# Causal attention heads: one mask product of 384 columns at the head of each score bank

**Trace summary.** One profiled execution on the slowest core, in us unless ns is written; L12 is line 12 of the kernel. 1 busy time (PEld: TensorE's weight loads), 2 busy tenths in 40 slices (PEclk: granted clock), 3 DMA queues, 4 the chain that ended last, 5 costly groups with the idle time before them and its releaser, 6 DMA issues. The chain is left out here.

```text
span 763.8 us, 16933 instructions; the slowest of 8 cores (749.8 to 763.8 us)
## 1 busy us (share of the span) xinstructions
PE 643.7 (84%) x6120; PEld 399.6 (52%) x6120; DVE 596.4 (78%) x1222; ACT 472.1 (62%) x981; POOL 437.1 (57%) x509
## 2 busy tenths in 40 slices
PE   9206679999999999999999999997746888995994
PEld 6206246565656565666665666655423444442553
DVE  3997579998998989898989898976698767332445
ACT  2020478889797879797979797976327554332320
POOL 4000798887979797979797969791043444210000
PEclk9758799999999999999999999998757778556898
DMA  6600201010600061025103410103400000000000
GB/s 147 199 0 0 57 1 50 11 41 26 168 25 27 25 168 47 5 59 135 50 1 92 101 51 2 50 2 101 116 1 2 1 1 3 1 1 1 0 1 14
DMA packets 34388, 34.04 MB, mean 45 GB/s; under 512 B 6529, under 2 KB 26754, under 8 KB 34306
## 3 DMA queue, kind: packets, MB, share of 16 engines
q1 hardware_dynamic: 33584, 32.62, 16.0%
q10 hardware_dynamic: 722, 0.35, 0.3%
HBM read 21.68 MB, written 0.26 MB: 29 GB/s over the span
## 5 line engine op out<-in xcount | busy, mean ns | idle before, releaser
L672 POOL TENSOR_TENSOR stack_t<-stack_qc,stack_sinq 128x256 f32<-128x256 f32 x192 | 146.4, 784 | 49.6 <-ACT stack_qc L701 49.6
L666 POOL TENSOR_TENSOR stack_rn<-stack_ss,all_neg_half 128x8 f32<-128x8 f32 x96 | 162.0, 1688 | 12.6 <-DVE stack_ss L875 12.6
L764 PE MATMUL stack_q_ps<-early_wqk,stack_XT 128*128 128x512 f32 x192 | 106.1, 639 | 1.6 <-DVE stack_qk L894 1.6
L716 ACT COPY early_QT<-stack_tr_ps 64x256 f32<-64x256 f32 x192 | 70.7, 368 | 44.1 <-PE stack_tr_ps L776 39.0
L875 DVE TENSOR_REDUCE stack_ss<-stack_sq 128x8 f32<-128x512 f32 x96 | 65.0, 677 | 8.6 <-ACT stack_sq L697 8.6
L697 ACT ACTIVATE stack_sq<-stack_q_ps 128x512 f32<-128x512 f32 x96 | 58.3, 607 | 19.9 <-PE stack_q_ps L764 19.8
L776 PEld LDWEIGHTS stack_tr_ps<-all_first_ident,stack_qk 128*128 128x128 f32 x384 | 44.7, 143 | 48.2 <-DVE stack_qk L894 29.3
L776 PE MATMUL stack_tr_ps<-all_first_ident,stack_qk 128*128 128x128 f32 x384 | 61.0, 282 | 8.7 <-DVE stack_qk L894 8.4
L677 POOL TENSOR_TENSOR stack_t<-stack_t 128x512 f32<-128x512 f32 x48 | 61.0, 1271 | 2.1 <-DVE stack_t L883 0.3
L701 ACT COPY stack_qc<-stack_q_ps 128x512 f32<-128x512 f32 x96 | 57.2, 596 | 3.0 <-PE stack_q_ps L764 1.4
L730 ACT COPY early_PT<-stack_s_ps 64x512 f32<-64x512 f32 x96 | 55.7, 580 | 3.7 <-PE stack_s_ps L796 2.7
(11 more groups left out here) (308 smaller groups left out, 1507.7 us busy)
## 6 DMA issues: line engine op xcount, KB each, us to landing
stack_V<-stack_V SPq DMA_DIRECT2D x24, 384.0 KB, 3.4
early_wqk<-in_wqkv SPq DMA_DIRECT2D x12, 512.0 KB, 6.5
early_wv<-in_wqkv SPq DMA_DIRECT2D x6, 512.0 KB, 9.1
early_wo<-in_wo SPq DMA_DIRECT2D x6, 512.0 KB, 9.7
early_w<-in_w SPq DMA_DIRECT2D x6, 341.0 KB, 9.2
stack_V<-stack_V SPq DMA_DIRECT2D x24, 64.0 KB, 3.2
early_w<-in_w SPq DMA_DIRECT2D x6, 192.0 KB, 7.1
early_wqk<-in_moe_w_g SPq DMA_DIRECT2D x1, 1024.0 KB, 9.4
```

Source lines behind the costliest of these rows:

```text
L666: pool.tensor_tensor(rn[:, n, :], ss[:, n, :], neg_half[:, 0:8], ALU.pow).then_inc(rn_made.sem, 1)
L672: last = pool.tensor_tensor(o, x, s, ALU.mult)
L716: copy(QT[rows, 2 * g:2 * g + 2, 4 * t:4 * t + 4, h, :], tr_ps[rows, 0:2, :].rearrange("p c (w x) -> p c w x", x=W))
L764: mm(bank(i, step, n)[:], hT(n % 2), wqk[:, p, n // 2].rearrange("p c n -> p (c n)"), start=True, stop=True) \
```

**Starting point.**

| what | value |
|---|---|
| time, median of 3 runs | 755.92 us |
| the profiled execution: its time | 765.79 us |
| its span on the slowest core (core 3) | 763.8 us |
| spans of the eight cores | 749.8, 752.8, 754.9, 763.8, 749.9, 752.1, 752.2, 749.9 us |
| mean granted TensorE clock of the eight cores | 0.910, 0.911, 0.890, 0.879, 0.910, 0.913, 0.909, 0.906 |
| busy on core 3: TensorE products, VectorE, ScalarE, GpSimd | 84%, 78%, 62%, 57% |
| mask products of `s` (L1348), 128 x 128 | 64, 11.3 us busy |
| mask products of `sT` (L1372), 128 x 128 | 64, 11.1 us busy |

**Reference program.**

```python
scores = jnp.einsum('bhqd,bhkd->bhqk', q, k) / np.sqrt(HD)     # HD = 8, H = 16, 256 tokens
causal = jnp.tril(jnp.ones((s, s), dtype=bool))
scores = jnp.where(causal[None, None], scores, jnp.finfo(scores.dtype).min)
attn = jax.nn.softmax(scores, axis=-1)
ctx = jnp.einsum('bhqk,bhkd->bqhd', attn, v).reshape(b, s, H * HD)
attn_out = ctx @ Wo
```

**Modification.** In causal turns each of the two score banks of a pair now opens with one product of 384 columns that writes the mask (zeros where nothing is masked) over the whole bank in use. All products in row halves then add to it and follow one another, with no full-array product between them. The table of the mask is laid out for that, in two sets of three blocks of 128 columns. In `s` the second half of the tokens lies right behind the first, at columns 128 to 383, and the reductions read it there. The turns without a mask keep their products. The table `AT`, which sets the order of all steps, has new numbers in all four turns.

```diff
-    s_ps = [banks["q"][1 + e][:].rearrange("p (t k) -> p t k", t=HALVES) for e in range(2)]
+    s_ps = [banks["q"][1 + e][:] for e in range(2)]
...
+            for e in range(2) if causal else ():
+                mm(s_ps[e][:, 0:3 * P], identb[:], mask[:, 0, :], start=True, stop=False, skip_group_check=True)
             for t in range(HALVES):
                 own = slice(t * P, (t + 1) * P)
-                keys = P * (t + 1) if causal else T
+                keys = slice(P * t, P * (2 * t + 1)) if causal else slice(T * t, T * (t + 1))
                 for e in range(2):
                     rows = slice(ROWS * e, ROWS * (e + 1))
-                    last = mm(s_ps[e][:, t, 0:keys], pair_qk[rows, n, own], pair_qk[rows, n, T:T + keys], start=True, stop=not causal,
-                              skip_group_check=True, tile_position=(ROWS * e, 0))
-                for e in range(2) if causal else ():
-                    last = mm(s_ps[e][:, t, own], identb[:], mask[:, t, own], start=False, stop=True, skip_group_check=True)
+                    last = mm(s_ps[e][:, keys], pair_qk[rows, n, own], pair_qk[rows, n, T:T + keys.stop - keys.start], start=not causal,
+                              stop=t == HALVES - 1 or not causal, skip_group_check=True, tile_position=(ROWS * e, 0))
             last.then_inc(s_made.sem, 1)
...
+            for e in range(2) if causal else ():
+                mm(sT_ps[e][:, 0:3 * P], identb[:], mask[:, 1, :], start=True, stop=False, skip_group_check=True)
             for c in range(HALVES):
-                first, own = P * c if causal else 0, slice(c * P, (c + 1) * P)
+                first = P * c if causal else 0
                 for e in range(2):
                     rows = slice(ROWS * e, ROWS * (e + 1))
                     mm(sT_ps[e][:, c * T:(c + 1) * T - first], pair_qk[rows, n, T + c * P:T + (c + 1) * P], pair_qk[rows, n, first:T],
-                       start=True, stop=False, skip_group_check=True, tile_position=(ROWS * e, 0))
-                for e in range(2) if causal else ():
-                    mm(sT_ps[e][:, c * T:c * T + P], mask[:, c, own], identb[:], start=False, stop=False, skip_group_check=True)
+                       start=not causal, stop=False, skip_group_check=True, tile_position=(ROWS * e, 0))
                 for e in range(2):
                     rows = slice(ROWS * e, ROWS * (e + 1))
                     last = mm(sT_ps[e][:, c * T:(c + 1) * T - first], chosen[rows, 2 * (n % 2) + e, :], topT[rows, g % 2, first:T],
-                              start=False, stop=True, skip_group_check=True, tile_position=(ROWS * e, 0))
+                              start=False, stop=c == HALVES - 1 or not causal, skip_group_check=True, tile_position=(ROWS * e, 0))
...
-                red(own[:, 0:1], s[:, 0, 0:P], op=ALU.max, axis=X_AXIS, negate=True)
-                red(own[:, 1:2], s[:, 1, :], op=ALU.max, axis=X_AXIS, negate=True).then_inc(top_made.sem, 1)
+                red(own[:, 0:1], s[:, 0:P], op=ALU.max, axis=X_AXIS, negate=True)
+                red(own[:, 1:2], s[:, P:3 * P], op=ALU.max, axis=X_AXIS, negate=True).then_inc(top_made.sem, 1)
...
-            "causal": own("causal", [HALVES, T], BF16), "chosen": own("chosen", [4, P], BF16)}
+            "causal": own("causal", [2, 3 * P], BF16), "chosen": own("chosen", [4, P], BF16)}
...
+    see, free = np.where(t[None, :P] <= t[:P, None], 0.0, MASKED), np.zeros((P, P))
+    a["causal"] = np.concatenate([see, free, see, see.T, free, see.T], 1).astype(ml_dtypes.bfloat16)
```

More of the change, by code:

```diff
@@ L1053, in head_attention @@
         "wflip": ((441.57,), (476.61,)),
[L1054 to L1067, removed]
+        "result": ((440.797,), (480.55,)),
+        "x": ((442.223,), (481.01,), (527.88,), (558.87,)),
+        "xT": ((453.62,), (488.42,), (531.22,), (561.69,)),
@@ new lines, in head_attention @@
+        "xTkeep": ((455.355,), (489.3,), (531.29,), (561.76,)),
+        "qkv": ((455.57, 463.185), (490.87, 493.6), (532.86, 534.04), (563.33, 564.83)),
+        "x1": ((451.183,), (484.3,)),
+        "xh": ((453.067,), (487.59,), (530.42,), (560.89,)),
+        "qkvk": ((454.95, 463.065), (492.62, 497.16), (533.26, 535.11), (563.73, 565.53)),
+        "rad": ((456.833,), (489.63,)),
+        "rope": ((458.717, 465.692, 466.925, 468.157, 469.9), (494.67, 497.8, 498.89, 501.78, 503.47), (533.7, 535.7), (564.83, 565.97)),
@@ L1068, in head_attention @@
+        "r0": ((444.99,), (482.42,)),
+        "r1": ((454.3,), (485.71,), (528.54,), (559.53,)),
+        "v": ((472.983,), (513.49,), (535.55,), (589.99,)),
+        "last": ((473.917,), (506.65,)),
         "qk": (
[4 rows of a table removed]
[4 rows of a table added]
         ),
         "s": (
[4 rows of a table removed]
[4 rows of a table added]
         ),
         "topT": (
[L1081 to L1084, removed]
+            (490.37, 494.64, 500.48, 508.48),
+            (521.42, 525.26, 533.36, 539.13),
+            (551.22, 557.66, 564.69, 576.29),
+            (580.95, 585.67, 591.76, 596.05),
@@ L1085, in head_attention @@
         ),
         "sT": (
[4 rows of a table removed]
-        ),
[L1092 to L1096, removed]
[4 rows of a table added]
+        ),
+        "pv": (
+            (498.37, 505.1, 510.41, 516.44),
+            (528.55, 535.01, 539.27, 548.52),
+            (559.39, 569.13, 575.49, 582.34),
+            (592.72, 597.05, 599.65, 603.23),
+        ),
@@ L1097, in head_attention @@
+        "o": ((518.19, 520.23), (550.29, 551.8), (586.67, 589.09), (604.69, 606.02)),
+        "att": ((522.15,), (553.17,), (591.51,), (607.35,)),
+        "y": ((523.23,), (554.13,), (594.78,), (608.31,)),
+        "splita": ((475.35,), (508.29,), (537.11,), (566.76,)),
         "top": (
[4 rows of a table removed]
-        ),
[L1103 to L1106, removed]
[4 rows of a table added]
+        ),
@@ L1107, in head_attention @@
+        "ok": ((519.16, 521.2), (550.85, 552.18), (587.05, 589.47), (605.07, 606.4)),
+        "yk": ((523.55,), (554.51,), (595.1,), (608.63,)),
+        "xdone": ((527.34,), (558.33,)),
+        "root": ((471.61,), (504.96,)),
         "keep": (
[4 rows of a table removed]
[4 rows of a table added]
         ),
         "topkeep": (
[L1114 to L1117, removed]
+            (490.3, 494.58, 500.88, 508.4),
+            (521.34, 525.39, 533.57, 539.05),
+            (551.47, 559.05, 565.49, 576.21),
+            (581.75, 585.59, 592.98, 597.85),
@@ L1118, in head_attention @@
         ),
         "exp": (
[4 rows of a table removed]
[4 rows of a table added]
         ),
         "okeep": (
[L1126 to L1129, removed]
-        ),
-        "attk": ((520.58,), (550.95,), (588.72,), (606.54,)),
-        "splitb": ((474.46,), (506.2,), (536.42,), (563.62,)),
+            (501.86, 509.38, 511.49, 517.18),
+            (533.95, 536.09, 545.71, 549.26),
+            (562.76, 569.93, 580.12, 582.86),
@@ L1133, in head_attention @@
+            (595.58, 598.23, 600.45, 603.75),
+        ),
+        "attk": ((522.31,), (553.21,), (591.55,), (607.39,)),
+        "splitb": ((474.46,), (507.81,), (538.2,), (566.28,)),
         "topsplit": (
[L1134 to L1137, removed]
+            (487.18, 492.21, 496.75, 506.05),
+            (518.75, 522.83, 530.01, 536.7),
+            (548.79, 554.07, 561.59, 573.54),
+            (578.44, 583.24, 588.8, 593.62),
@@ L1138, in head_attention @@
         ),
-        "r2": ((523.74,), (554.1,)),
+        "r2": ((525.46,), (556.42,)),
         "cleared": ((420.72, 453.01),),
@@ L1522, in dve_step @@
             if causal:
-                red(own[:, 0:1], s[:, 0, 0:P], op=ALU.max, axis=X_AXIS, negate=True)
-                red(own[:, 1:2], s[:, 1, :], op=ALU.max, axis=X_AXIS, negate=True).then_inc(top_made.sem, 1)
+                red(own[:, 0:1], s[:, 0:P], op=ALU.max, axis=X_AXIS, negate=True)
+                red(own[:, 1:2], s[:, P:3 * P], op=ALU.max, axis=X_AXIS, negate=True).then_inc(top_made.sem, 1)
             else:
-                red(own, s, op=ALU.max, axis=X_AXIS, negate=True).then_inc(top_made.sem, 1)
+                red(own, s.rearrange("p (t k) -> p t k", t=HALVES), op=ALU.max, axis=X_AXIS, negate=True).then_inc(top_made.sem, 1)
         elif step == "ok":
@@ L1912 @@
     t = np.arange(T)
-    see = np.where(t[None, :] <= t[:, None], 0.0, MASKED)
-    fold = lambda x: x.reshape(HALVES, P, T).transpose(1, 0, 2).astype(ml_dtypes.bfloat16)
-    a["causal"] = fold(see)
+    see, free = np.where(t[None, :P] <= t[:P, None], 0.0, MASKED), np.zeros((P, P))
+    a["causal"] = np.concatenate([see, free, see, see.T, free, see.T], 1).astype(ml_dtypes.bfloat16)
     chosen = np.zeros((2, 64, 4, P))
```

**After the run.** The kernel now needs 1.4% less time.

The changed kernel takes 748.33 us (median of 4 runs) against 759.34 us for the kernel before in the same comparison; the ratio is 0.9856, with a 95% interval of 0.9809 to 0.9902. On a second chip, run again beside other kernels, it was 0.9887 (0.9849 to 0.9925), 749.24 us against 760.01 us. It is faster by a little over 1%, more than the 0.5% forecast.

A forecast was written before the change was run, and what follows sets the result against it. TensorE was taken to bound the second causal turn, and the first only in part. Savings of 2.4 us in the second and 1.1 in the first sum to 3.5 us less, or 752.4 us, range 748.5 to 757.0 us.

The forecast's parts named there:

- TensorE sets the pace in the last causal turn: Second causal turn, core 3: TensorE busy for all of 655 to 670 us, VectorE working only 4.43 us of 15.
- A change of kind: Score steps s and sT: each switch between row-half and full-array mask products costs about 0.10 us, 0.11 at the 0.50 clock.
- the 256 added columns per step: Score steps: the wider full-array mask products add 0.13 us per step at clock 0.81 and 0.21 us at 0.50.
- A pair of steps saves 0.24 to 0.34 us, eight pairs 1.9 to 2.7 us: Second causal turn: s plus sT saves 0.34 us at clock 0.81, 0.24 at 0.50; eight pairs nearly all on the path.
- About 1.1 us from the first causal turn: First causal turn: a third to a half of 2.7 us counts, as VectorE's reductions and next-turn preparation hold part.
- The other engines keep their work, and the new order of steps counts as zero: VectorE and ScalarE keep their work; the reordered steps of the other turns count as zero.
- The clock as a given: Causal turns: savings per pair of steps were priced at granted clocks of 0.81 and 0.50.
- the way to a slower kernel: Ahead of the second causal turn TensorE idles longer; slowest core keeps 0.50 for 15 us more, costing 5.7 us: about 758 us.

**Why the prediction was wrong.**

The forecast was 752.4 us, 3.5 us less than before, with 748.5 to 757.0 us as the range. Measured were 748.33 us and a ratio of 0.9856 (0.9809 to 0.9902), and 0.9887 (0.9849 to 0.9925) on a second chip. The direction held, the time is just below the range and the gain, 8.6 to 11 us, is two and a half to three times the forecast.

**Main cause.** The gain is two terms of similar size, and the forecast had only one. The first is the shorter steps, with fewer changes between full-array products and products in row halves. With TensorE's idle time ahead of the last causal turn filled by thrown-away products in both kernels, so that the clock stays at 1.00 there, that turn takes 26.47 us on every core instead of 30.20, 3.7 us less, and the whole kernels differ by 0.9878/0.9925, about 3.6 us. The second is the clock at the head of that turn. Filling the idle time in the kernel before, and changing nothing else, made it 0.75% faster (0.9925, interval 0.9895 to 0.9955), about 5.7 us, while the same in the changed kernel made no measurable difference. So the change also brought most of what the filling brings: 8.6 us in all on that chip, 1.1% of 760, of which about 4 are steps and 4 to 5 are clock. The interval of each ratio is about 3 us to either side, so the split is rough. A smaller part of the clock's share lies behind the last turn: a later stretch at 0.50 fell from 20.5 to 13.7 us on core 0, and what follows the turn's last product with the values (`pv`) there from 71.1 to 69.5 us. No run separates that term.

**Point by point.**

- *TensorE sets the pace in the last causal turn.* Right. The turn fell from 32.15 to 27.81 us on core 0, and from 30.20 to 26.47 us on every core with the idle time filled and the clock at 1.00 on both sides.
- *A change of kind, from products of the full array to products in row halves or back, costs 0.10 us, and the 256 added columns per step cost their time by the clock.* Right in size. At full clock `sT` fell from 1.08 to 0.85 us, and the transposes ahead of it from 0.32 to 0.24 us. The Trainium skill, "TensorEngine Tiling (Array Packing)", section Key Properties, says that changing the tiling mode drains TensorE; the trace agrees, since a pair in row halves of 256 columns takes 0.12 us ahead of another and 0.21 us ahead of a full-array product. The columns cost what was said too: with the middle block of 128 columns left out of each mask product, `sT` took 0.75 us instead of 0.85, and with the old alternation but masks of 128 and 256 columns the kernel was 0.42% slower than before (1.0042, interval 1.0013 to 1.0071).
- *A pair of steps saves 0.24 to 0.34 us, eight pairs 1.9 to 2.7 us.* Too low, because it was worked out at clocks of 0.50 and 0.81. At full clock, where most cores are, the same arithmetic gives 6 x 0.10 - 2 x 0.11 = 0.38 us, or 3.0 us for eight. A pair read from core 0 at full clock went from 2.71 to 2.28 us, which is 0.43 us, or 3.4 us for eight. The turn measured 3.7 us (30.20 to 26.47); the last 0.3 us is not accounted for.
- *About 1.1 us from the first causal turn.* A little high. From the first transposes of one turn to those of the next, core 0 went from 28.8 to 27.9 us and others from 28.8 to 28.2 us, but two cores took 29.1 and 29.5 us. With the idle time ahead of the next turn filled, it was 28.5 to 28.8 us and became 27.8 to 28.3 us.
- *The other engines keep their work, and the new order of steps counts as zero.* Right. VectorE's two reductions of a step take 282 and 414 ns before and 283 and 415 ns after, and the new numbers of the table leave every engine's sequence as it was.
- *The clock as a given.* This is the step that failed. The forecast took the 0.50 of core 3 as the speed at which the last turn runs, the same on both sides, and used the clock only as the way to a slower kernel, by a longer stretch at 0.50. TensorE did idle longer ahead of the turn (3.16 against 2.70 us on core 0), but the stretch got shorter. In the kernel before, the turn ran at 0.50 for 5.1 to 6.6 us of busy time on five cores, 13.7 us on two and 34.1 us on core 3 (span 763.8 us, the slowest); in the changed kernel for 3.4 us on seven cores and not at all on one. The other cores' stretches stood in the trace of the kernel before and were not weighed.

**What sets the stretch.** Not the wide products: the kernel with two opening masks of 128 columns in place of each of 384 had the same 3.4 us on five of eight cores (5.9 on three that sat at a clock of 0.81), and one with wide masks in the old alternation had 6.1 to 6.8. Nor the last turn's own products: the changed form of the products in the first causal turn alone gave 3.4 us on seven of eight cores, and in the last turn alone 5.1 to 6.6 us on six of eight. It follows the turn before, which ends sooner, so that TensorE waits 3.16 instead of 2.70 us for the same preparation by VectorE. What goes with the length is whether TensorE is back at work before or after the clock falls. On core 0 before, the clock fell at 646.05 us and work resumed at 646.48; after, work resumed at 645.05 and the clock fell at 645.30. The other traces sort much the same way. Over the seven traces without the filling (eight last turns each) there are 20 turns, of either form, in which work resumed just behind the fall (by 0.3 to 1.7 us), and in all 20 the clock stayed at 0.50 for 6.8 us. There are 32 in which work resumed just ahead of it (by 0.1 to 1.7 us), and in 26 of them the clock stayed at 0.50 for 3.4 us. The other six are all from kernels with the old alternation in both causal turns: 6.8 us in three, 13.7 us in two (cores 1 and 5 before) and 34.1 us in one (core 3 before). In one more turn the clock had fallen 10 us ahead. Why the clock stays low so long on these, though TensorE is busy without a gap, is open, and so is why three cores with a wait of 3.16 us had no fall at all.

**What to carry to other kernels.**

Price a step at the clock of the cores that will be slowest after the change, and look at every core, not only the one on the page: here a wait of 2.7 us that costs nothing by itself cost about 5.7 us behind it, as the engine restarted at half clock into a stage that it alone limits. To split a gain into work and clock, put thrown-away products into the idle gap of both kernels and compare them stage by stage, since the clock can still differ further on. And products of the full array and of row halves belong in blocks of their own where, as here, a change of kind costs 0.10 us: a mask product three times as wide at the head of a bank was cheaper than narrow ones in between, and two narrow ones at the head were cheaper still per step (0.75 against 0.85 us for `sT`).

**What the runs showed that was not expected.**

- A turn that ends earlier and leaves TensorE idle for longer (3.16 against 2.70 us) was followed by a shorter stretch at half clock, 3.4 us instead of 5 to 34 us.
- Fourteen useless products of 384 columns, 2.45 us of work, put into an idle gap made the kernel before faster by 0.75%.
- The old form suffers less from half clock than its columns say: a pair of 256 columns ahead of a mask product took 0.21 us at clock 1.00 and 0.32 us at 0.50, a factor of 1.5. The columns alone would double; the rest, the change of kind, is 0.10 and 0.11 us.
